# Moving three function table loads of ScalarE ahead of the stage that uses them

### What is the reference?

```python
x = L0_attn_u
x = x + _layernorm(_L0_attn_ref(_layernorm(x, axis=-1), ...), axis=-1)   # state-space mixer: exp, log, silu
x = x + _layernorm(_L0_ffn_ref(_layernorm(x, axis=-1), ...), axis=-1)    # 16 routed experts: sigmoid, squared relu
x = x + _layernorm(_L1_attn_ref(_layernorm(x, axis=-1), ...), axis=-1)   # squared attention: sqrt, square
x = x + _layernorm(_L1_ffn_ref(_layernorm(x, axis=-1), ...), axis=-1)    # 8 experts by top-p: silu, exp
return x
```

### What does the change do?

Three calls of `use_tables` leave the first place in ScalarE's stream of stages 2, 3 and 4 and go into the stream of the stage before: the sigmoid table behind the last silu of the first stage, the square-root table behind the last rounding of weights in the second, the silu table behind the rounding of `o` in the third. The number of loads stays 7.

```diff
 # top_p_ffn (stage 4)
-                use_tables(act, SILU)
                 act.wait_ge(weights.router_landed, 16)
                 act.activation(rw_hi[:, :, :], rw[:, :, :], ACT.Copy).then_inc(s_rws, 1)
...
 # squared_attention (stage 3)
-                use_tables(act, SQRT)
                 for what, n, part in steps():
...
                         act.activation(o_hi[:, n, :], shared("o", n)[:, 0:OWN], ACT.Copy).then_inc(s_ohi, 1)
+                        if n == 1:
+                            use_tables(act, SILU)
...
 # routed_ffn (stage 2)
-                use_tables(act, SIGMOID)
                 for k in range(KH):
                     prep.take_hi(act, k, turned[k])
...
                 folded.split_hi(act, False)
+                use_tables(act, SQRT)
                 for t in range(NT + 1):
...
 # mamba (stage 1)
                         act.activation(zs[:, t, :], bank_of("z", t)[:, :], ACT.Silu).then_inc(sems["zs"], 1)
                         if t == KI - 1:
+                            use_tables(act, SIGMOID)
                             split_next_hi(range(0, 2))
```

### What does the profiler show before the change?

How to read it: one execution, slowest core, us unless ns; L and a number is a source line. 1 busy time by engine, 2 the same in 40 slices (tenths; PEclk the granted TensorE clock), 3 DMA queues, 4 the chain that set the end, 5 groups by cost and what they waited for, 6 DMA issues and landing times. The chain is left out here.

```text
span 266.9 us, 4390 instructions; the slowest of 8 cores (264.8 to 266.9 us)
## 1 busy us (share of the span) xinstructions
PE 232.8 (87%) x1535; PEld 192.2 (72%) x1535; DVE 169.1 (63%) x360; ACT 157.0 (59%) x307; POOL 135.1 (51%) x172
## 2 busy tenths in 40 slices
PE   7793999989659999679899799988999889999971
PEld 7682887788547566548659545466999789999971
DVE  3782135986856999976547524365437967776764
ACT  6548367243745678683535898846596275567421
POOL 5041922536601976575692264483772545785302
PEclk9999599999999999988999999999999999999998
DMA  6994000000000000000079920000003456350001
GB/s 172 355 321 164 1 2 2 0 0 2 0 2 2 0 1 0 0 1 2 0 206 295 336 111 4 0 2 2 0 2 109 147 218 227 74 174 2 1 0 39
DMA packets 3333, 19.88 MB, mean 74 GB/s; under 512 B 1008, under 2 KB 1264, under 8 KB 2032
## 3 DMA queue, kind: packets, MB, share of 16 engines
q1 hardware_dynamic: 3312, 19.61, 22.3%
HBM read 19.34 MB, written 0.26 MB: 73 GB/s over the span
## 5 line engine op out<-in xcount | busy, mean ns | idle before, releaser
L86 PE MATMUL ffn_bank<-ffn_xT_hi,all_w_lo 128*128 128x256 f32 (+2 forms) x136 | 39.3, 289 | 0.0
L320 POOL TENSOR_TENSOR all_w_lo<-all_w,third_w_hi 128x512 fp32r<-128x512 f32 x16 | 22.3, 1425 | 14.9 <-ACT third_w_hi L316 14.9
L320 POOL TENSOR_TENSOR all_w_lo<-all_w,ffn_w_hi 128x512 fp32r<-128x512 f32 x16 | 22.1, 1413 | 14.5 <-ACT ffn_w_hi L316 14.5
L437 ACT ACTIVATE ffn_h_hi<-ffn_h 128x512 fp32r<-128x512 f32 x16 | 10.1, 632 | 28.2 <-DVE ffn_h L519 28.2
L86 PEld LDWEIGHTS ffn_bank<-ffn_xT_hi,all_w_lo 128*128 128x128 f32 (+1 forms) x136 | 25.4, 187 | 0.6
L1299 POOL TENSOR_TENSOR ffn_h_lo<-ffn_h,ffn_h_hi 128x512 fp32r<-128x512 f32 x14 | 18.9, 1353 | 8.0 <-ACT ffn_h_hi L1353 7.9
L84 PE MATMUL ffn_bank<-ffn_xT_hi,ffn_w_hi 128*128 128x256 f32 x64 | 18.3, 287 | 2.0 <-DVE ffn_h L519 2.0
L891 POOL TENSOR_TENSOR attn_at<-attn_at,attn_tri 128x256 f32<-128x256 f32 (+1 forms) x12 | 10.9, 917 | 17.8 <-ACT attn_at L951 17.8
L84 PE MATMUL ffn_bank<-ffn_xT_hi,third_w_hi 128*128 128x256 f32 x64 | 18.3, 286 | 1.1 <-DVE ffn_xT_lo L250 0.7
L522 DVE TENSOR_TENSOR ffn_h_lo<-ffn_h,ffn_h_hi 128x512 fp32r<-128x512 f32 x16 | 11.7, 734 | 11.2 <-ACT ffn_h_hi L437 11.2
L85 PE MATMUL ffn_bank<-ffn_xT_lo,third_w_hi 128*128 128x256 f32 x64 | 18.1, 283 | 0.0
(11 more groups left out here) (376 smaller groups left out, 768.0 us busy)
## 6 DMA issues: line engine op xcount, KB each, us to landing
all_w<-w SPq DMA_DIRECT2D x8, 1536.0 KB, 8.8
all_w<-w SPq DMA_DIRECT2D x1, 3216.0 KB, 18.5
attn_staged<-w SPq DMA_DIRECT2D x3, 512.0 KB, 8.5
all_w<-w SPq DMA_DIRECT2D x1, 1024.0 KB, 20.1
all_x<-x SPq DMA_DIRECT2D x2, 256.0 KB, 3.5
attn_staged<-w SPq DMA_DIRECT2D x1, 280.0 KB, 6.4
out<-all_x SPq DMA_DIRECT2D x2, 128.0 KB, 1.7
all_carry<-carry SPq DMA_DIRECT2D x1, 0.5 KB, 9.6
```

The lines of the kernel that those rows point to most:

```text
L86: return pe.matmul(out, w_lo, x_hi, start=False, stop=stop, skip_group_check=True)
L320: return eng.tensor_tensor(self.lo[:, at, cols], self.staged[:, at, cols], self.hi[e % len(self.hi)][:, cols], ALU.subtract)
```

### What were the times without the change?

| what | before |
|---|---|
| time, median of 3 (us) | 268.7 (268.52 to 269.18) |
| time of the profiled execution (us) | 268.58 |
| its span, slowest core (us) | 266.9 |
| spans of the 8 cores (us) | 264.8 to 266.9 |
| busy PE / DVE / ACT / POOL (us) | 232.8 / 169.1 / 157.0 / 135.1 |
| table loads on ACT | 7, together 9.0 us |
| starts of the loads that begin stages 2, 3 and 4 (us) | 75.02, 132.68, 184.21 |

### What happened to the run time?

Run time went down by 0.73%.

| what | before | after |
|---|---|---|
| time, median of 8 runs each (us) | 269.0 | 267.09 |
| ratio to the kernel before | 1 | 0.9927 (95%: 0.9905 to 0.9949) |
| time of the profiled execution (us) | 268.58 | 266.31 |
| its span, slowest core; spans of all 8 (us) | 266.9; 264.8 to 266.9 | 264.6; 263.4 to 264.6 |

The kernel is about 2.0 us faster (0.73% of 269.0; the interval is 1.4 to 2.6 us). One of the eight runs of the kernel after took 280.75 us, the four cores of one die at a lower granted clock (0.82 to 0.83 against 0.95 to 0.97), and the ratio leaves such runs out.

A forecast was written before the change was run, and what follows sets the result against it. The prediction took the serial chain behind the table load at three stage borders as the bound: 0.5 + 0.5 + 0.9 = 1.9 us off 268.7 gives 266.8 us, with 266.1 to 268.0 in 8 cases of 10.

The forecast's parts named there:

- the excess of the load over the transposes: Starts of stages 2, 3 and 4: what counts is how long the 1.28 us load outlasts the first transposes.
- The sizes: Gains claimed at the starts of stages 2, 3 and 4: 0.5, 0.5 and 0.9 us.
- a guessed hand-over of 0.1 us: Stage 2 start: about 0.1 us from the transposes' end, about 75.7, to the rounding xT_hi, near 75.8.
- a second limit: Stage 3 start: products also wait for GpSimd's memset, ending at 134.79; they would start near 134.95 instead of 135.45.
- stage 4 gains most: Stage 4 start: four transposes ahead, router's 0.22 us rounding behind the load; first product from 186.50 to about 185.6, 0.9 us.
- The products on unused data: Stage 4 start: four warming products, claimed to have just left TensorE when the first product starts at about 185.6.
- the loads cost nothing where they went: Loads land in ScalarE's idle 4.99, 3.44 and 4.15 us; GpSimd takes up two roundings delayed 1.28 us, nothing lost.
- the three gains add up: Each border begins with a barrier, so 0.5 + 0.5 + 0.9 = 1.9 us come off the kernel.
- The way to the other side: GpSimd late for stage 1's norms, or shifted work at lower clock: about 1 us over the gain, 269.7 us; slower 0.03.

### Why was the prediction right?

The main cause of the measured 2.0 us: at each of the three borders the load of 1.28 us, issued by ScalarE right behind the barrier, outlasted the transposes for which the rounding would otherwise have waited. Taking it away shortened the way from the first transpose to the first real product from 3.23 to 2.64 us (all cores but one), 2.73 to 2.13 and 2.26 to 1.39 us, 2.06 us together. Nothing behind the first products got shorter; those parts together were 0.55 us longer in the mean of the cores, within the spread between cores. The mean span of the eight cores therefore fell by 1.68 us and that of the slowest core by 2.3, so that 2.0 in the times comes so close to 2.06 at the borders is in part luck.

- That a border gains the excess of the load over the transposes, not the load: right. With another, different load added at each border, which can hide behind nothing, each border grew by its whole 1.28 us (to 4.52, 4.01 and 3.54 us; the kernel took 275.27 us against 268.51).
- The sizes, forecast as 0.5, 0.5 and 0.9 us: measured 0.59, 0.60 and 0.87. The first two were a little small, as the rounding starts 0.67 us behind the first transpose and not the 0.75 that had been read from the pace of the transposes and a guessed hand-over of 0.1 us.
- That stage 3 comes close to a second limit, a memset of GpSimd on which the first products wait: right, and it is reached, at no cost yet. In the kernel after, the memset ends at 133.59 and the first product starts at 133.65 with the memset as the releaser that the trace names, 0.84 us behind the start of `xT_lo` as before. By these rows (an estimate) an earlier rounding would gain at most 0.06 us more here unless the memset moves too.
- That stage 4 gains most: right, since only four transposes stand ahead there and the router's rounding of 0.22 us, formerly behind the load, came out of the way too. Behind the first transpose the rounding came 0.93 us earlier (0.45 us instead of 1.38) and the first product 0.87. The products on unused data were forecast to have just left TensorE by then; in the trace of the kernel after they run until 184.04, and the first product, at 183.88, starts 0.06 us behind its weight load, where before it started with it. With the load of stage 4 alone moved, that border shrank from 2.26 to 1.39 us and the two others not at all; the kernel took 267.25 us against 268.55.
- That the loads cost nothing where they went: right. ScalarE's idle times there were 4.99, 3.44 and 4.15 us and are 3.55, 2.49 and 2.84. But these gaps were not needed: with the loads left in their own stages, only behind the rounding, the kernel took 266.41 us against 268.55, a ratio of 0.9923 where the change has 0.9927. What counted was to leave the place ahead of the rounding.
- That the three gains add up, as a barrier stands ahead of each: right. 1.9 us were forecast, 2.06 are in the trace and 2.0 (1.4 to 2.6) in the times.
- The way to the other side, late GpSimd in stage 1 or shifted work under a lower clock, for more than is gained: neither turned the result. GpSimd was not late: it takes up the moved roundings' rests and then stands idle for 2.66 us where it was 2.65, and stage 1 took 73.83 us to the first transpose of stage 2 against 74.01. The granted clock was lower: its mean was 0.962 to 0.978 on the cores before and 0.953 to 0.963 after. Part of it is a stretch from about 226 to 240 us at 0.81, on all eight cores after and on none before. Behind the first product of stage 4 five cores after took 80.72 to 81.00 us and three took 80.14 to 80.33, against 80.34 to 80.55 on all eight before. So up to about half a us of the gain may have been given back on five cores, 0.2 us in the mean.

The row of granted clock in the page of the kernel after shows that fall (40 slices of 6.6 us, in tenths; the 33rd, 35th and 36th begin at 212, 225 and 231 us):

```profile
PEclk9999599999999999988999999999999979889999
```

Two stretches of the slowest core, in the kernel before (core 3) and after (core 5), with the products made in 10 us (columns: stretch, its length, PE, PEld, DVE, ACT, POOL with instructions, granted clock, DMA share, GB/s):

```profile
230.00:240.00 10.00, 10.00 (x86) 9.91 (x85) 7.48 (x10) 5.36 (x10) 7.30 (x6) 1.00 0.54 159
```

```profile
230.00:240.00 10.00, 10.00 (x77) 10.00 (x77) 6.78 (x11) 6.06 (x12) 5.92 (x4) 0.81 0.42 157
```

Whether the change brought the 0.81 is open. Apart from the execution of 280.75 us, those of the kernel after have a mean granted clock of 0.952 to 0.959, and the kernel with its loads behind the rounding 0.970 to 0.974 (0.973 is the mean of the cores of the profiled execution before), with no such stretch in its trace. But of the eight executions of the kernel before that the result was compared with, no clock is on record.

The Trainium skill ("ScalarE: Activation LUTs", "What ACT_TABLE_LOAD costs") gives about 1283 ns for a load and a drain of about 1380 ns beside it, 2.66 us for a switch of tables. An estimate from its drain is that each border would have had up to 1.4 us more to give. This trace agrees with the first figure (1283 ns for all seven loads) and not with the second: the rounding starts 0.01 us behind the end of the load (75.02 + 1.28 = 76.30, and 76.31), two different loads in a row took 2.57 us together, and a load placed right behind a silu starts 0.01 us behind its end (45.65 + 0.60 = 46.25, and 46.26).

### What carries over to other kernels?

Price an instruction at the head of a stage by how long it outlasts what its successor would wait for anyway, border by border, and read both ends from the timeline: three loads of 1.28 us were worth 0.59, 0.60 and 0.87 us. Put such a load behind the first hand-over of the stage or into idle time ahead of it; here both were worth the same (266.41 us against 268.55, and 267.09 against 269.0), and the nearer place is the simpler one. Look for the wait that comes next: at one border a memset now ends 0.06 us ahead of the first product. The price is not the same in both directions: 3.85 us of loading added at these borders cost 6.8 us, and the granted clock was lower at two of them. Where a change acts on every core alike, compare the mean span of the cores as well: with one load moved it fell by 0.86 us, as its border did, while the slowest core's time fell by 1.3.

### What did the runs show of the hardware?

- A table load took 1283 ns whichever of these tables, and nothing visible came with it: work stands directly ahead of it and behind it.
- Of two loads of the same table in a row only one ran (seven in the trace); two of different tables both ran (ten in the trace).
- With 1.28 us more of loading at each border, TensorE's granted clock fell to 0.50 for 3 to 7 us at two of the three borders, on seven of eight cores each, and nothing was lost behind the third (48.80 us from stage 3's first product to the first transpose of stage 4, 48.81 before). At the first of these two borders three cores of the kernel before have such a fall too. Which core escapes is not settled: core 6 did in stage 2, core 2 in stage 4, with the same gaps as the others.
- The part between the first product of stage 2 and the start of stage 3 takes 53.4 us on three cores of the kernel before and 54.4 to 54.9 on the other five, in one execution. The three have a granted clock of 1.00 all through it; each of the five falls to 0.60 to 0.78, in the mean of 4 us, between 104 and 124 us. This is a spread of over 1 us in each core's time with which any change of this size has to compete. In the kernel after all eight cores have the fall.
